# Graph attention layers on one core: the first norm centred before its root is there, and two dots moved ahead of the low half of turned h

## The diff under test

The function that made h for a pair of tiles is cut in two. `center1` subtracts the mean and multiplies by the scale g1; it now waits for the moments of the pair alone. `scale1` waits for the root and does the rest. VectorE's order is now centre pair 1, centre pair 0, scale pair 1, scale pair 0. After that come the dots of tiles 0 and 1 of unit n, then the low half of turned h, then the dots of tile 2. The first dot waits for the leaky step of the unit before (`leaked`), not for its exponentials (`prob_set`).

```diff
-                        dve.wait_ge(prob_set, u.at)
+                        dve.wait_ge(leaked, u.at)
...
-            def affine1(u, pair):
+            def center1(u, pair):
...
-                dve.wait_ge(rstd1_set, u.at + steps(2 * pair + 2, 4))
-                for n, t in enumerate((2 * pair, 2 * pair + 1)):
+                for half in range(2):
+                    dve.wait_ge(moments1, u.at + steps(4 * pair + 3 + half, 8))
+                for t in (2 * pair, 2 * pair + 1):
                     centered = y1_row(t) if pair else h[:, t, :]
                     v_.scalar_tensor_tensor(out=centered, in0=y1_row(t), scalar=mv1[:, t, 0:1],
                                             in1=g1_bc[:, u.layer, :], op0=ALU.subtract, op1=ALU.mult)\
                         .then_inc(centered1, steps(1, NT))
+
+            def scale1(u, pair):
+
+                dve.wait_ge(rstd1_set, u.at + steps(2 * pair + 2, 4))
                 for n, t in enumerate((2 * pair, 2 * pair + 1)):
...
                 if v:
-                    affine1(v, 1)
-                    affine1(v, 0)
+                    center1(v, 1)
+                    center1(v, 0)
+                    scale1(v, 1)
+                    scale1(v, 0)
+                if n:
+                    dots(n, 0)
+                    dots(n, 1)
                 if v:
                     h_lo(v, 0)
                     h_lo(v, 1)
                 if n:
-                    for t in range(NT - 1):
-                        dots(n, t)
+                    dots(n, 2)
```

## The computation

```python
for l in range(3):
    si = x @ attn_w[l, :d]                     # two dots per node
    sj = x @ attn_w[l, d:]
    scores = si[:, :, None] + sj[:, None, :] + attn_b[l]
    scores = jnp.where(scores >= 0, scores, 0.2 * scores)
    scores = jnp.where(mask, scores, -jnp.inf)
    attn = jax.nn.softmax(scores, axis=-1)
    agg = jnp.einsum('bij,bjd->bid', attn, x)
    h = layernorm(x + agg, g1[l], beta1[l])    # the first norm
    ff = jax.nn.gelu(h @ W1[l] + b1[l], approximate=False) @ W2[l] + b2[l]
    x = layernorm(h + ff, g2[l], beta2[l])
x = _layernorm(x0 + x)                         # x0: the input; no scale or shift
```

## The kernel as it stood

| | before |
|---|---|
| time, median of 3 (lowest to highest) | 1641.86 us (1641.09 to 1645.78) |
| the profiled execution: time / span | 1643.32 us / 1641.5 us |
| PE busy | 1541.5 us (94%) |
| DVE busy | 1379.7 us (84%) |
| ACT busy | 1233.7 us (75%) |
| POOL busy | 963.1 us (59%) |
| mean granted TensorE clock | 0.991 |
| chain that ended last, by engine | PE 33%, DVE 31%, issue 22%, ACT 7% |

### One profiled run, no edit

The page is one execution under the profiler, slowest core; times in us unless marked ns, Lnnn a source line. Parts: engine busy times, 40 slices in busy tenths (PEclk is TensorE's granted clock), DMA queues, the critical chain, the costliest instruction groups (busy, mean ns, idle before and its releaser), DMA issues.

```text
span 1641.5 us, 34697 instructions
## 1 busy us (share of the span) xinstructions
PE 1541.5 (94%) x10560; PEld 1407.8 (86%) x10560; DVE 1379.7 (84%) x3646; ACT 1233.7 (75%) x2095; POOL 963.1 (59%) x1457
## 2 busy tenths in 40 slices
PE   3899999999999999999999999999999999999996
PEld 3788988898889888898888888888888888888895
DVE  5688888888888888888888888888888998898975
ACT  5678877887787777777777777777787788778863
POOL 3356565656465655554555455555666676767676
PEclk9899999999999999999999999999999999999998
DMA  7523222322221231112111211221222212221221
GB/s 228 161 78 116 79 102 92 111 83 101 94 91 65 78 117 53 63 67 78 53 65 65 78 53 65 76 93 53 69 87 78 78 65 94 76 90 65 65 65 52
DMA packets 72939, 137.12 MB, mean 84 GB/s; under 512 B 7216, under 2 KB 44976, under 8 KB 72752
## 3 DMA queue, kind: packets, MB, share of 16 engines
q1 hardware_dynamic: 72752, 134.90, 24.1%
HBM read 101.33 MB, written 33.55 MB: 82 GB/s over the span
## 4 chain that ended last, share of the span: by engine, by line
PE 33%; DVE 31%; issue 22%; ACT 7%; POOL 3%; DMA 2%; DVEq 1%; SPq 0%; ACTq 0%; POOLq 0%
PE ps_hid L755 13%; PE ps_acc L819 8%; DVE score L897 5%; PE ps_turn L769 5%; DVE hid_lo L976 5%; PE ps_acc L796 4%; DVE h L962 4%; PE ps_turn L831 3%; ACT hid L661 3%; DVE stats L939 2%; ACT hid_hi L668 2%; DVE mv L943 2%; DVE h L956 2%; POOL rstd L458 2%; DVE ps_acc L956 1%
## 5 line engine op out<-in xcount | busy, mean ns | idle before, releaser
L819 PE MATMUL ps_acc<-w_hi,hid_hi 128*128 128x256 f32 x1536 | 439.9, 286 | 3.0 <-DVE hid_lo L976 2.0
L819 PE MATMUL ps_acc<-w_hi,hid_lo 128*128 128x256 f32 x1536 | 434.7, 283 | 0.0
L819 PE MATMUL ps_acc<-w_lo,hid_hi 128*128 128x256 f32 x1536 | 432.3, 281 | 0.0
L456 POOL TENSOR_TENSOR var<-mv,eps_t 128x2 f32<-128x2 f32 x224 | 59.6, 266 | 573.0 <-DVE mv L943 572.9
L661 ACT ACTIVATE hid<-ps_hid,b_col 128x512 f32<-128x512 f32 x384 | 261.6, 681 | 118.9 <-PE ps_hid L755 118.9
L976 DVE TENSOR_TENSOR hid_lo<-hid,hid_hi 128x512 fp32r<-128x512 f32 x384 | 276.7, 740 | 48.3 <-ACT hid_hi L668 47.6
L755 PE MATMUL ps_hid<-ht_hi,w_hi 128*128 128x512 f32 x768 | 315.9, 411 | 0.0
L755 PE MATMUL ps_hid<-ht_hi,w_lo 128*128 128x512 f32 x768 | 304.6, 397 | 0.0
L755 PE MATMUL ps_hid<-ht_lo,w_hi 128*128 128x512 f32 x768 | 304.5, 396 | 0.0
L819 PEld LDWEIGHTS ps_acc<-w_hi,hid_hi 128*128 128x128 f32 x1536 | 290.2, 189 | 5.1 <-DVE hid_lo L976 2.6
L819 PEld LDWEIGHTS ps_acc<-w_lo,hid_hi 128*128 128x128 f32 x1536 | 292.4, 190 | 0.0
(11 more groups left out here) (74 smaller groups left out, 3397.0 us busy)
## 6 DMA issues: line engine op xcount, KB each, us to landing
adj_t<-in_adj SPq DMA_DIRECT2D x16, 1024.0 KB, 6.5
x_mid<-x_new SPq DMA_DIRECT2D x32, 512.0 KB, 2.6
x_t<-x_mid SPq DMA_DIRECT2D x32, 512.0 KB, 3.6
no_edge<-masks SPq DMA_DIRECT2D x32, 512.0 KB, 3.3
x_res<-x_mid SPq DMA_DIRECT2D x32, 512.0 KB, 4.5
x_t<-in_x SPq DMA_DIRECT2D x16, 512.0 KB, 4.1
masks<-no_edge SPq DMA_DIRECT2D x16, 512.0 KB, 3.1
x_res<-in_x SPq DMA_DIRECT2D x16, 512.0 KB, 5.1
```

The source lines that it names most:

```text
L456: tt(var[:, s], mv[:, s, 1], eps_t[:, s], ALU.add).then_inc(signal, steps(1, of))
L819: mm = nc.tensor.matmul(ps_acc[pair][:, half * D:(half + 1) * D], g[:, k, cols], w[:, k, :], start=(n == 0), stop=(n == len(terms) - 1))
```

## Measured

Change in run time: -2.4%.

The kernel takes 1603.58 us (median of four runs, 1602.66 to 1604.21); the kernel before, on the same chip, 1641.47 us (also the median of four). The ratio is 0.9763, with a 95% interval of 0.9752 to 0.9775.

The account below looks back on a forecast made before the run. The prediction took TensorE to bound the kernel, standing still for VectorE at each slot's end. From 1642 us it took 26 us of waits for h and 12 us for the probabilities' low half, giving 1604 us, range 1588 to 1628.

Parts of the forecast that it names:

- recorded wait of about 1.1 us: TensorE's wait for h before turning it: about 1.1 us in each of 32 units, besides 9.0 us once at the start.
- up to 2 us: Third layer: two dots fill VectorE's wait for the high half of h; probabilities' low half comes up to 2 us earlier.
- The first term: TensorE's waits for h at slot ends: early centring was to remove about 26 of 34.7 us.
- the second: Third layer, TensorE's waits for the low half of the probabilities: moving two dots was to remove about 12 of 17.5 us.
- The danger that was named: Moved dots block 2.4 us before h's low half; TensorE waits 0.5 us more per slot: about 1665 us; slower, chance 0.05.

## Review

### Why the prediction was right

The forecast was 1604 us; it came out at 1603.58. Its sum was 26 us from the first two layers and 12 us from the third.

**The main cause: h got out of the way of x_lo.** x_lo is GpSimd's long instruction (about 2.5 us) that makes the low half of a later unit's x. The prediction said that h was late because its last two scalings start just behind x_lo and come through only when that ends, and that centring early lets them start ahead of it. That is what the runs showed. The two scalings took 3.02 us before and 1.75 us after, and TensorE's waits for h before it turns it fell from 43.7 to 10.3 us. With the change left out and x_lo alone made to wait for h, the scalings took 0.87 us and the kernel 1607.59 us, 34.7 us less than the kernel before took beside it (1642.26), though VectorE still stood idle for 1.32 us at the root. So filling that idle time was one way to get past x_lo; the idle time itself cost nothing once x_lo was out of the way, for a plain unit of the first layer took 31.5 us with it and without it. With centring ahead alone the kernel took 1612.24 us, and the first two layers had their full gain.

Below, the time of a unit is that from one reciprocal of VectorE to the next (there is one in each unit), and the time of a layer is the sum over its units (15 of them in the third layer), in one profiled execution. A plain unit has the time that comes most often in its layer.

**The first two layers: 26 us forecast, 30.8 us measured** (525.8 + 526.6 - 510.6 - 511.0). Plain units gained more than the recorded wait of about 1.1 us: in the first layer 1.36 us each, 32.89 to 31.53. About 0.2 us of the rest is the turning of h itself: its eight matmuls took 1.09 us behind the wait and 0.87 us without one, in a slot of the second layer.

Some was given back, which the prediction did not see: four units take 1.1 to 1.4 us longer than before, 4.9 us in all, 3.7 of them in these two layers. Three of the four (the second unit of all and the first of the second and of the third layer) pay for the order "centre both pairs, then scale". It puts two centrings of pair 0 in front of the scaling of pair 1, for which feed waits. A long GpSimd instruction comes right behind the root in these units (the low half of new weights at a layer's start, x_lo in the second unit of all), and the centrings of pair 0 are caught behind it. VectorE's and GpSimd's timelines of the kernel after, in the first unit of the second layer, which went from 36.77 to 37.86 us:

```profile
550.28 5.18 DVE L957 SCALAR_TENSOR_TENSOR h<-y,mv,g_bc 128x256 f32<-128x256 f32 x2
555.39 0.86 DVE L967 SCALAR_TENSOR_TENSOR h<-ps_acc,rstd,beta_bc 128x256 f32<-128x256 f32 x2
```
```profile
550.51 4.67 POOL L439 TENSOR_TENSOR w_lo<-w_stage,w_hi 128x2048 fp32r<-128x2048 f32 x1
```

TensorE's feed waits 3.2 us for h in that unit; over the span its waits for h grew from 0.9 to 9.0 us. With centring ahead alone the three units took 33.39, 37.88 and 36.39 us, within 0.02 us of the whole change, so this cost is the centring's. With the old order and x_lo behind h, the unit shown took 36.80 us, as before the change. With x_lo put behind the moved dots, the second unit of all took 31.94 us, against 31.93 before the change and 33.37 after.

The fourth is the first unit of all (34.17 us before, 35.34 after), and there the dots cost: with centring ahead alone it took 34.46 us. The moved dots stand in front of the low half of turned h, three of their four instructions take 0.93 to 0.94 us beside short GpSimd instructions, and TensorE's wait for that low half grows from 0.8 to 1.7 us.

**The third layer: 12 us forecast, 9.4 us measured** (500.2 - 490.8). The forecast put this on the dots alone, as a term to be added to the first. That step was wrong, though its size was near. With the dots moved alone the kernel took 1654.10 us, slower than before, and the third layer took 11.4 us longer; with centring alone it took 1.2 us longer; with both, 9.4 us less. The dots move into time that is free only if h is early. With h late, they stand between h and its low half, one of them is caught behind x_lo for 2.61 us, and TensorE waits 1.37 us for that low half. The size was smaller than forecast because the dot left behind was still held by x_lo (1.40 us): the low half of the probabilities came 1.31 us sooner behind that of turned h (5.16 us before, 3.85 after), not up to 2 us.

**How near it came was partly luck.** The first term was 4.8 us too small and the second 2.6 us too large, and the two misses have opposite signs. The layers' gains add up to 40.2 us in the two profiled executions, where the medians differ by 37.9 us.

**The danger that was named** (the moved dots are held by x_lo in front of the low half of h, about 1665 us) is thus real, and is what happened in the third layer without the centring. In the whole change a dot of the first two layers is held too, 2.60 us instead of 0.47. There it fills time in which VectorE would have waited for the high half of turned h: with x_lo put behind the dots, they were free and a plain unit took the same 31.53 us.

**Busy time misled.** VectorE's busy time rose by 60.6 us (1379.7 to 1440.3) with the same work, while the kernel became faster: the held dot alone is listed with 2.60 us instead of 0.47. With x_lo behind h alone the busy time was 1316.8 us.

What stays open: a plain unit of the third layer takes 32.50 us, about 1 us more than one of the others, and TensorE still waits 6.9 us in that layer for the low half of the probabilities. With x_lo behind h and no part of the change, the first two layers took 1016.9 us, 4.7 us less than with the whole change, 3.5 of them in the three of the four slower units that lie in these layers; that wait together with the dots' move was not tried, nor was a centring order that keeps clear of the new weights. The first dot's earlier wait was not tried apart from the dots' move.

### What to carry to other kernels

When a short instruction takes several times its usual time, look at what runs on GpSimd beside it. Moving the long GpSimd instruction behind the urgent ones by a single semaphore can be worth almost as much as reordering the urgent work: here 1607.59 us against 1603.58, from about 1642. Two moves in one queue need not add up: the second may live on the slack that the first makes, and cost time without it.

### What the runs showed of the hardware

What gets held depends here on where the operands lie. The scaling of h with both tensors in SBUF took 0.47 us at the least and up to 2.62 us in the kernel before; the same scaling with one tensor in PSUM took 0.472 to 0.477 us in all 96. The rows that show both kinds, from the kernel before (duration in ns, least/median/most):

```profile
L962 DVE SCALAR_TENSOR_TENSOR h<-ps_acc,rstd,beta_bc x96: 472/475/477, 42.6 to 1593.8; 128x256 f32<-128x256 f32 x96
L962 DVE SCALAR_TENSOR_TENSOR h<-h,rstd,beta_bc x96: 471/955/2622, 44.8 to 1596.5; 128x256 f32<-128x256 f32 x96
```

It is not that the scalings with PSUM never met x_lo. In the first unit of the same trace two of them ran inside its 2.35 us and took 0.86 us together:

```profile
41.67 2.35 POOL L450 TENSOR_TENSOR x_lo<-x_t,x_hi 128x1024 fp32r<-128x1024 f32 x1
...
42.63 0.86 DVE L962 SCALAR_TENSOR_TENSOR h<-ps_acc,rstd,beta_bc 128x256 f32<-128x256 f32 x2
```

The Trainium skill says in "SBUF — State Buffer", section "Who interferes with whom", that a VectorE instruction with two inputs in SBUF contends with a GpSimd instruction that reads SBUF, and that whichever issues later is blocked until the other ends. The traces here agree: in the kernel before, two scalings with both tensors in SBUF started at 801.65, 0.24 us behind x_lo, and took 3.02 us, which ends 0.68 us after x_lo does; started ahead of x_lo, in the kernel before with x_lo put behind h, the two took 0.87 us together.

Against a run of short GpSimd instructions both engines' instructions get longer, as if they took turns: in the third layer of the kernel after, four dot instructions beside GpSimd's work on x_new took 0.94 to 0.96 us each, about twice the 0.41 to 0.48 us that they take alone, and one of the GpSimd instructions beside them 0.93 us, where the shortest of its kind took 0.72 us.
